# Two changes in one kernel: expert routing by an inverse permutation with a gather and a scatter per slot, and the attention's input products in three split passes

## The chip, the cores and the metric

The kernel runs as one program on one core of a Trainium2 chip. The metric is the device time of one execution in microseconds (us). TensorE (PE) does the matrix products into PSUM, VectorE (DVE), ScalarE (ACT) and GpSimd (POOL) work on SBUF (the first two also on PSUM), and the queues of SyncE (SP) and POOL issue transfers. PEld is the load of a product's stationary operand.

## The reference, cut to what matters

All stages work on x of 16 sequences of 512 tokens of 128 features. Between the stages the sum of a stage's output and its input is normalised (no scale or shift).

```python
x = norm(x + L0_attn(x))            # retention, 8 heads
# L0_ffn: one of 8 experts per token
logits = x @ Wr; probs = softmax(logits)
e = argmax(probs); p_max = max(probs)
out = p_max * (gelu(x @ W1[e] + b1[e]) @ W2[e] + b2[e])
x = norm(x + out)
# L1_attn: 8 blocks, one after the other
q, k, v = x @ Wq + bq, x @ Wk + bk, x @ Wv + bv
Q, K = elu(q) + 1, elu(k) + 1
KV = sum_over_tokens(K * v); Ksum = sum_over_tokens(K)
V = Q * KV / (Q * Ksum + eps)
x = layernorm(x + gelu(V @ Wo + bo))
x = layernorm(x + gelu(gelu(x @ Wf1 + bf1) @ Wf2 + bf2))
x = norm(x + L1_attn(x)); x = norm(x + L1_local(x))
```

## The kernel before

`program` runs eight phases, each with a barrier of all engines and a clearing of its semaphores behind it: `l0_retention`, `norm_and_route`, `l0_experts`, `gather_and_norm`, `l1_attention`, `outer_norm`, `l1_local`, `outer_norm`. Within a phase each engine has its own program, ordered as written, and semaphores tie them. x stays in SBUF in two tiles, `xw_all` and `x_all`, whose sum is normalised.

`norm_and_route` normalises 16 sequences, computes the router's logits, and then works out on DVE, in a chain of small operations, a position for each token in a list sorted by expert, in which each expert starts on a new slot of 128 rows (72 slots). The result is `place` (a position for each token) and `tile_expert` (an expert for each slot). A zeroed DRAM table `x_sorted` is written meanwhile.

`l0_experts` scatters the tokens first: 64 indirect DMAs of 128 rows on POOL (line 1983), all of which SP awaits. Then a pipeline goes over the 72 slots: SP loads a slot from `x_sorted`, PE transposes it and multiplies with the expert's two matrices (lines 2028, 2034, 2041), DVE adds biases (2062, 2067, 2074), ACT copies the expert's weights and applies GELU (2092, 2097), SP stores the slot in `y_sorted`. The expert weights are loaded at the phase's start.

`gather_and_norm` gathers the results back into token order with 64 indirect DMAs on POOL (line 2148), multiplies with `p_max` and adds the token (DVE, line 2161), and normalises; POOL's work of the norm stands between its gathers.

`l1_attention` is a software pipeline over 128 steps (8 blocks by 16 sequences): a step does the input products of one sequence and later parts of sequences up to seven steps back. Where the lag wraps a block the steps are written out (seven of 16), the rest run in a loop. Its first hidden product is done in split form (`split_matmul`, lines 44 to 46): an operand is rounded to the type float32r (`hi`), the rest kept in a second one (`lo`), and three single passes lo*hi, hi*lo, hi*hi replace one product in float32, which the trace shows as two instructions. K, Q and V (lines 293, 295, 328) are in float32. The rest for the split, `x1_lo`, is a subtraction on DVE (line 424).

Of the kernel before, what the change touches and what calls it, by code (L numbers as in the profile page):

```python
# [78 lines left out]
def l1_attention(nc, ctx, g, w):  # L79
# [130 lines left out]
    def _(sp):  # L210
# [23 lines left out]
        with sp.Fori(0, A_BLOCKS - 1) as b:  # L234
            sp.wait_ge(w_f1_split, b + 1)
            load_f1(b + 1)
            sp.wait_ge(v_mm, done(b * B + (B - 1)))
# [4 lines left out]
            load_f(b + 1)

    @block.tensor
    def _(pe):
# [12 lines left out]
        def step(blk, n):  # L258
# [26 lines left out]
            if there[6]:  # L285
                second_product(3, at - 6).then_inc(f2_mm, 1)
            if there[0]:
                if isinstance(n, int) and n == 0:
# [4 lines left out]
                pe.matmul(bank[:, KB, :], w_qkv[:, 1, :], x, start=True, stop=True).then_inc(k_mm, 1)
                pe.wait_ge(eq_done, done(at - 1))
                pe.matmul(bank[:, QB, :], w_qkv[:, 0, :], x, start=True, stop=True).then_inc(q_mm, 1)
            if there[5]:
# [36 lines left out]
    def _(act):  # L333
# [8 lines left out]
        def step(blk, n):  # L342
# [5 lines left out]
            if there[1]:  # L348
# [12 lines left out]
            if there[1]:  # L361
                act.wait_ge(q_mm, done(at - 1))
                act.wait_ge(q_done, done(at - 2))
                apart(act, g)
                act.activation(re[:, 0, :], bank[:, QB, :], ACT.Relu, bias=col("bq", b))
                act.activation(ex[:, 0, :], bank[:, QB, :], ACT.Exp, bias=col("bq", b)).then_inc(eq_done, 1)
# [38 lines left out]
    def _(dve):  # L405
# [13 lines left out]
        def step(blk, n):  # L419
            at = blk * B + n  # L420
            there = [has(blk, n, lag) for lag in range(LAST + 1)]
            if there[5]:
                dve.wait_ge(x1_hi_done, done(at - 5))
                dve.tensor_tensor(x1_lo[:, :], xw[:, seq(n, 5), :], x1_hi[:, :].bitcast(F32), ALU.subtract).then_inc(x1_split, 1)  # L424
# [22 lines left out]
            if there[2]:  # L447
                j, two = at - 2, bass.ds(seq(n, 2), 1)
                dve.wait_ge(coef, done(j))
                apart(dve, g)  # L450
                dve.reciprocal(rks[:, two], rks[:, two]).then_inc(rec, 1)
                dve.wait_ge(rec, done(j))
                dve.tensor_tensor(va[:, two], kvsum[:, two], rks[:, two], ALU.mult)
                dve.scalar_tensor_tensor(out=nva[:, two], in0=kvsum[:, two], scalar=-1.0,
                                         in1=rks[:, two], op0=ALU.mult, op1=ALU.mult).then_inc(va_done, 1)
            if there[1]:
# [1794 lines left out]
```

## Time and profile before

| | us |
|---|---|
| median of 3 runs | 3992.88 (3990.99 to 3996.99) |
| the profiled execution | 3994.43 |
| its span, first to last instruction | 3992.6 |
| PE busy in the span | 3526.3 |
| DVE busy | 3201.2 |
| ACT busy | 3005.0 |
| POOL busy | 1800.6 |

A busy time is a sum over stages with different limits. What bounds a stage is read from that stage: which engine has no idle time in it, and what the others wait for. The profiled execution took 1.55 us more than the median of the runs.

### The profile page before, as it was taken

Reading aid. Unit: us, or ns where it says so; the run is one execution under the profiler, and the core shown is the slowest. Engines: PE = TensorE matmul, PEld = TensorE weight load, DVE = VectorE, ACT = ScalarE, POOL = GpSimd, SP = SyncE. Lnnn points to the kernel's source line nnn. Section 1 sums busy time; section 2 is a strip of 40 time slices with the busy share of each in tenths; the row PEclk is TensorE's granted clock in tenths of the full one; section 3 lists DMA queues with packets and bytes.
Section 4 is the critical chain, followed back from the end, with each engine's and each line's share of the span. In section 5 each row is a group of like instructions: output and inputs, shape, how many; then the busy total and the mean of one; then the engine's idle time right before and its main releaser. Section 6 shows DMA issues by size and latency. Waiting matters only on the chain. (4 is left out here: it accounts for less than half of the span.)

```text
span 3992.6 us, 94580 instructions
## 1 busy us (share of the span) xinstructions
PE 3526.3 (88%) x25712; PEld 2417.4 (61%) x25713; DVE 3201.2 (80%) x10898; ACT 3005.0 (75%) x6251; POOL 1800.6 (45%) x2013
## 2 busy tenths in 40 slices
PE   7999609539999999999999986999998989999987
PEld 5777509415555555555555554777775567777754
DVE  6888505449989999898999976988896788988876
ACT  2333405459999999999999966999996489999934
POOL 2222260444544555454545545555552155555512
PEclk9999859769999999999999998999998999999988
DMA  1000122110000000000000000000000000000001
GB/s 32 11 11 10 50 95 63 49 32 0 9 0 9 2 7 2 7 2 7 3 6 3 3 1 24 0 0 0 0 0 12 2 5 0 0 0 0 0 0 43
DMA packets 62083, 49.57 MB, mean 12 GB/s; under 512 B 8749, under 2 KB 54770, under 8 KB 61810
## 3 DMA queue, kind: packets, MB, share of 16 engines
q1 hardware_dynamic: 57842, 39.70, 3.2%
q0 software_dynamic: 4096, 8.40, 0.7%
q14 instruction: 110, 0.90, 0.1%
q8 instruction: 35, 0.57, 0.1%
HBM read 30.24 MB, written 17.83 MB: 12 GB/s over the span
## 5 line engine op out<-in xcount | busy, mean ns | idle before, releaser
L270 PE MATMUL bank<-a_hid,a_w_f 128*128 128x512 f32 x1024 | 524.8, 595 | 0.0
L923 ACT ACTIVATE l_pb<-l_sm,l_nmx,l_rs 128x128 f32<-128x128 f32 x1024 | 495.7, 499 | 0.0
L380 ACT ACTIVATE a_hid<-bank,a_cols 128x512 f32<-128x512 f32 x512 | 348.1, 687 | 74.1 <-PE bank L46 70.7
L416 DVE TENSOR_SCALAR a_xn<-bank,a_mv,a_rstd 128x128 f32<-128x128 f32 x1024 | 347.9, 402 | 15.8 <-POOL a_rstd L500 6.5
L44 PE MATMUL bank<-a_x_lo,a_w_f_hi 128*128 128x512 f32 x512 | 341.7, 667 | 18.2 <-DVE a_x_lo L424 14.8
L500 POOL TENSOR_TENSOR a_rstd<-a_ve,a_mhalf 128x4 f32<-128x4 f32 x256 | 321.3, 1255 | 21.3
L498 POOL TENSOR_SCALAR a_ve<-a_mv 128x4 f32<-128x4 f32 x256 | 73.0, 285 | 438.1 <-DVE a_mv L75 438.1
L1025 DVE CUSTOM_DVE_ANT_0 l_sm<-bank,l_band 128x128 f32<-128x128 f32 x1024 | 234.2, 284 | 22.5 <-PE bank L796 21.2
L511 POOL TENSOR_TENSOR a_y<-a_ffo,xw_all 128x512 f32<-128x512 f32 x128 | 188.8, 1475 | 138.4 <-ACT a_ffo L386 138.3
L515 POOL TENSOR_TENSOR a_y<-a_att,xw_all 128x512 f32<-128x512 f32 x128 | 164.9, 1289 | 183.8 <-ACT a_att L398 183.8
L1016 DVE TENSOR_TENSOR l_ra<-bank,l_tab 128x512 f32<-128x512 f32 x256 | 175.5, 685 | 84.0 <-ACT l_sq L944 81.1
L70 DVE BATCH_NORM_STATS2 a_st<-bank 128x6 f32<-128x128 f32 x1024 | 226.5, 283 | 17.1 <-PE bank L255 17.0
L270 PEld LDWEIGHTS bank<-a_hid,a_w_f 128*128 128x128 f32 x1024 | 175.3, 191 | 74.1 <-issue 62.7
L1176 POOL TENSOR_TENSOR l_rs<-l_ss,l_mhalf 128x8 f32<-128x8 f32 x128 | 213.4, 1667 | 10.6
L1174 POOL TENSOR_SCALAR l_ss<-l_ss 128x16 f32<-128x16 f32 x128 | 34.0, 265 | 405.2 <-DVE l_ss L1066 405.2
L1166 POOL TENSOR_TENSOR l_rs<-l_ss,l_mhalf 128x8 f32<-128x8 f32 x128 | 210.3, 1643 | 0.0
L44 PE MATMUL bank<-l_w_qkv_lo,l_hs_hi 128*128 128x512 f32 x384 | 190.9, 497 | 21.4 <-POOL l_hs_lo L1154 21.0
L923 ACT ACTIVATION_READ_ACCUMULATOR l_pb<-l_sm,l_nmx,l_rs 128x1 f32 x1024 | 207.6, 203 | 0.0
L806 PE MATMUL bank<-l_vw,l_pt 128*64 128x64 f32 x2048 | 170.3, 226 | 39.1 <-ACT l_pt L949 37.2
L45 PE MATMUL bank<-a_x_hi,a_w_f_lo 128*128 128x512 f32 x512 | 202.6, 396 | 0.0
L46 PE MATMUL bank<-a_x_hi,a_w_f_hi 128*128 128x512 f32 x512 | 202.4, 395 | 0.0
L806 PEld LDWEIGHTS bank<-l_vw,l_pt 128*64 128x64 f32 x2048 | 138.4, 137 | 86.0 <-issue 86.0
(288 smaller groups left out, 11205.9 us busy)
## 6 DMA issues: line engine op xcount, KB each, us to landing
x_sorted<-nr_zeros SPq DMA_DIRECT2D x8, 576.0 KB, 6.6
ex_xin<-x_sorted SPq DMA_DIRECT2D x72, 64.0 KB, 1.8
y_sorted<-ex_yo SPq DMA_DIRECT2D x72, 64.0 KB, 1.6
l_xt<-in_L_attn_hidden_states SPq DMA_DIRECT2D x64, 64.0 KB, 1.8
a_w_f<-in_L_attn_Wf SPq DMA_DIRECT2D x16, 256.0 KB, 2.8
out_x<-n_xn SPq DMA_DIRECT2D x16, 256.0 KB, 2.3
ex_w<-in_L_ffn_W SPq DMA_DIRECT2D x8, 256.0 KB, 4.5
l_w_qkv<-in_L_ffn_wqkv SPq DMA_DIRECT2D x2, 768.0 KB, 4.6
```

Of the source, the lines that this page charges most:

```text
L44: pe.matmul(out, lhs[0], rhs[1], start=True, stop=False)
L45: pe.matmul(out, lhs[1], rhs[0], start=False, stop=False)
L70: last = dve.bn_stats(stats[:, c, :], x[:, c, :])
L270: return pe.matmul(bank[:, F, :], w_f2[:, f, :], hid[:, f, :], start=(f == 0), stop=(f == FT - 1))
L380: act.activation(hid[:, f, :], bank[:, H + f % 2, :], ACT.Gelu_apprx_tanh, bias=col_f1(b, f)).then_inc(h_done, 1)
L416: last = dve.tensor_scalar(dst[:, c, :], tiles(src)[:, c, :], mv[:, i, c, 0:1], rstd[:, i, c:c + 1], ALU.subtract, ALU.mult)
L500: pool.tensor_tensor(rstd[:, i, :], ve[:, i, :], mhalf[:, :], ALU.pow).then_inc(rs_s, 1)
L806: mm = pe.matmul(bank[v * L_WIN:(v + 1) * L_WIN, O, h], pt[:, half, k, v * L_WIN:(v + 1) * L_WIN], values_of[:, cc, h], start=True, stop=True)
L923: a = act.activation(pb[:, c % 2, h, :], sm[:, h, :], ACT.Exp, bias=nmx[:, h:h + 1], scale=rs[:, cc, h:h + 1], accum_out=psum[:, c % 2, h: ...
L1025: x = dve.tensor_tensor_reduce(sm[:, h, :], bank[:, S0 + r, k * P:(k + 1) * P], allowed, 1.0, MASKED * 2, ALU.add, ALU.max, mx[:, h:h + 1])
L1166: pool.tensor_tensor(rs[:, c1, 0:L_HEADS], ss[:, 0:L_HEADS], mhalf[:, 0:L_HEADS], ALU.pow).then_inc(rs_done, 1)
L1176: pool.tensor_tensor(rs[:, c, L_HEADS:], ss[:, L_HEADS:], mhalf[:, 0:L_HEADS], ALU.pow).then_inc(rsk_done, 1)
```

## The change

Route. `norm_and_route` no longer zeroes a table; SP stores the normalised tokens to DRAM (`x_tok`) as they come. From each token's position it makes row (position modulo 128) and slot number, and inverts the map with 64 products on PE: a one-hot of the row times a one-hot of the slot, weighted with the token's number and with `p_max`. The result is, for each row of each slot, the token to take (`src`), the row to write (`dst`) and the weight. `l0_experts` then gathers each slot's tokens and scatters each slot's results by indirect DMAs on POOL, in turn, and DVE applies the weight and the residual. `second_norm` (in the place of `gather_and_norm`) loads rows in order from `y_tok` and only normalises.

Attention. K, Q and V become split products; the weights are split once a block on DVE, x in each step: `x_hi` on DVE, `x_lo` on POOL. `x1_lo` moves from DVE to POOL. PE's order changes (V opens the next step, K and Q stand later), so does that of DVE and ACT.

```diff
 # l1_attention
@@ PE
+            def input_product(bk, i):
+                return split_matmul(pe, bank[:, bk, :], (w_qkv_hi[:, i, :], w_qkv_lo[:, i, :]), (x_hi[:, :], x_lo[:, :]))
+            if there[1]:
+                pe.wait_ge(kv_done, done(at - 2))
+                input_product(VB, 2).then_inc(v_mm, 1)
...
-                pe.matmul(bank[:, KB, :], w_qkv[:, 1, :], x, start=True, stop=True).then_inc(k_mm, 1)
-                pe.wait_ge(eq_done, done(at - 1))
-                pe.matmul(bank[:, QB, :], w_qkv[:, 0, :], x, start=True, stop=True).then_inc(q_mm, 1)
+                pe.wait_ge(x_split, done(at))
                 pe.wait_ge(ek_done, done(at - 1))
+                input_product(KB, 1).then_inc(k_mm, 1)
...
-                pe.matmul(bank[:, VB, :], w_qkv[:, 2, :], x, start=True, stop=True).then_inc(v_mm, 1)
+                pe.wait_ge(eq_done, done(at - 1))
+                input_product(QB, 0).then_inc(q_mm, 1)
@@ DVE
-            if there[5]:
-                dve.wait_ge(x1_hi_done, done(at - 5))
-                dve.tensor_tensor(x1_lo[:, :], xw[:, seq(n, 5), :], x1_hi[:, :].bitcast(F32), ALU.subtract).then_inc(x1_split, 1)
+            if there[0]:
+                dve.wait_ge(x_done, at + 1)
+                dve.wait_ge(v_mm, done(at - 1))
+                dve.tensor_copy(x_hi[:, :], xw[:, seq(n, 0), :]).then_inc(x_hi_done, 1)
+                if isinstance(n, int) and n == 0:
+                    dve.tensor_copy(w_qkv_hi[:, :, :], w_qkv[:, :, :]).then_inc(w_qkv_hi_done, 1)
+                    dve.tensor_tensor(w_qkv_lo[:, :, :], w_qkv[:, :, :], w_qkv_hi[:, :, :].bitcast(F32), ALU.subtract).then_inc(w_qkv_split, 1)
@@ POOL
+            if has(blk, n, 5):
+                pool.wait_ge(x1_hi_done, done(at - 5))
+                pool.tensor_tensor(x1_lo[:, :], xw[:, seq(n, 5), :], x1_hi[:, :].bitcast(F32), ALU.subtract).then_inc(x1_split, 1)
             if has(blk, n, 7):
                 rs(1, mv2_done, ve2_done, rs2_done, done(at - 7))
+            if has(blk, n, 0):
+                pool.wait_ge(x_hi_done, done(at))
+                pool.tensor_tensor(x_lo[:, :], xw[:, seq(n, 0), :], x_hi[:, :].bitcast(F32), ALU.subtract).then_inc(x_split, 1)
 # norm_and_route
@@ PE, POOL, ACT and DVE, for q in range(16)
+            for j in range(4):
+                mm = pe.matmul(bank[:, 5, 0:2 * SLOTS].rearrange("p (a t) -> p a t", a=2), in_row[:, q % 4, j, :], told[:, q % 4, :, j, :],
+                               start=(q == 0 and j == 0), stop=(q == TILES // 4 - 1 and j == 3))
+            pool.tensor_tensor(told[:, q % 4, 1, :, :], in_col[:, q % 4, :, :],
+                               g.pmax[:, 4 * q:4 * q + 4].unsqueeze(2).broadcast_to([P, 4, SLOTS]), ALU.mult).then_inc(weight_done, 1)
+            for j in range(4):
+                x = act.activation(told[:, q % 4, 0, j, :], in_col[:, q % 4, j, :], ACT.Identity, scale=number[:, 4 * q + j:4 * q + j + 1])
+            dve.tensor_tensor(in_col[:, q % 4, :, :], slot[:, :].unsqueeze(1).broadcast_to([P, 4, SLOTS]),
+                              col_f[:, four].unsqueeze(2).broadcast_to([P, 4, SLOTS]), ALU.is_equal).then_inc(col_done, 1)
+            dve.tensor_tensor(in_row[:, q % 4, :, :], lane[:, :].unsqueeze(1).broadcast_to([P, 4, P]),
+                              row_f[:, four].unsqueeze(2).broadcast_to([P, 4, P]), ALU.is_equal).then_inc(row_done, 1)
 # l0_experts
@@ POOL
-        for k in range(TILES):
-            pool.indirect_dma_start(g.x_sorted, bass.IndirectOffsetOnAxis(g.place[:, k:k + 1], 0), tok[:, k, :], None).then_inc(g.scattered, 16)
+        AHEAD = 4
+        for m in range(-AHEAD, SLOTS + 4):
+            t = m + AHEAD
+            if t < SLOTS:
+                wait_count(pool, y_done, START + t - XB + 1 if t >= XB else 0)
+                pool.indirect_dma_start(xin[:, t % XB, :], None, g.x_tok, bass.IndirectOffsetOnAxis(g.src[:, t:t + 1], 0)).then_inc(x_in[t % XB], 16)
+            t = m - 4
+            if t >= 0:
+                pool.wait_ge(y_done, START + t + 1)
+                pool.indirect_dma_start(g.y_tok, bass.IndirectOffsetOnAxis(g.dst[:, t:t + 1], 0), yo[:, t % 4, :], None).then_inc(y_out[t % 4], 16)
@@ DVE
-                dve.tensor_tensor(yo[:, slot, :], bank[:, Y[q], 0:D], ...).then_inc(y_done, 1)
+                dve.tensor_tensor(yb[:, q, :], bank[:, Y[q], 0:D], ...).then_inc(yb_done, 1)
+                dve.scalar_tensor_tensor(out=yo[:, (c - 3) % 4, :], in0=yb[:, q, :], scalar=g.weight[:, bass.ds(m - 3, 1)],
+                                         in1=xin[:, (c - 3) % XB, :], op0=ALU.mult, op1=ALU.add).then_inc(y_done, 1)
 # second_norm
@@ SP
+            sp.dma_start(y[:, n % YB, :, :], g.y_tok[n * T:(n + 1) * T, :].rearrange("(k p) d -> p k d", p=P)).then_inc(y_in[n % YB], 16)
```

How the instructions stand. The first place is PE's loop body in `l1_attention`. The first piece is of before: from the last second product of a step (`a_hid`, `a_w_f`) over K and Q to the second hidden product in split form (`a_x_lo`, `a_x_hi`).

```order
L270 MATMUL bank<-a_hid,a_w_f 128x512
L291 REGISTER_ALU
L292 REGISTER_ALU
L293 ISA
L293 MATMUL bank<-xw_all,a_w_qkv 128x512
L295 MATMUL bank<-xw_all,a_w_qkv 128x512
L264 REGISTER_ALU
L44 MATMUL bank<-a_x_lo,a_w_f_hi 128x512
L45 MATMUL bank<-a_x_hi,a_w_f_lo 128x512
L46 MATMUL bank<-a_x_hi,a_w_f_hi 128x512
```

The same stretch of the changed kernel, in which the weights `a_w_qkv_hi` and `a_w_qkv_lo` mark the input products:

```order
L274 MATMUL bank<-a_hid,a_w_f 128x512
L268 REGISTER_ALU
L44 MATMUL bank<-a_x_lo,a_w_f_hi 128x512
L45 MATMUL bank<-a_x_hi,a_w_f_lo 128x512
L46 MATMUL bank<-a_x_hi,a_w_f_hi 128x512
L302 REGISTER_ALU
L303 REGISTER_ALU
L44 MATMUL bank<-a_x_lo,a_w_qkv_hi 128x512
L45 MATMUL bank<-a_x_hi,a_w_qkv_lo 128x512
L46 MATMUL bank<-a_x_hi,a_w_qkv_hi 128x512
```

K stands behind a hidden product now, as three passes; Q has gone to the step's end and V to the start of the next step.

The second place is POOL's queue around the expert phase. Of before, from the end of `norm_and_route` to the first norm of `gather_and_norm` (x64 is 64 instructions of one kind in a row):

```order
L1606 TENSOR_TENSOR nr_shift<-nr_nmean,nr_rstd 128x4
L58 UNCONDITIONAL_BRANCH
...
L1983 DMA x_sorted<-xw_all,place_all 9216x128 x64
...
L2148 DMA x_all<-y_sorted,place_all 128x128 x12
L1604 TENSOR_TENSOR gn_rstd<-gn_ve,gn_mhalf 128x4
L1606 TENSOR_TENSOR gn_shift<-gn_nmean,gn_rstd 128x4
```

Of the changed kernel, from the same end of the norms into the expert phase:

```order
L1629 TENSOR_TENSOR nr_shift<-nr_nmean,nr_rstd 128x4
L1874 TENSOR_TENSOR nr_told<-nr_in_col,pmax_all 128x288 x16
...
L2066 DMA ex_xin<-x_tok,src_all 128x128 x9
L2070 DMA y_tok<-ex_yo,dst_all 17408x128
L2066 DMA ex_xin<-x_tok,src_all 128x128
L2070 DMA y_tok<-ex_yo,dst_all 17408x128
```

The 64 scatters ahead of the slots and the 64 gathers behind them are gone. 72 gathers and 72 scatters stand inside the slot loop, alternating after the first nine gathers, and 16 multiplications stand ahead of them.

## Rows read from the trace of the kernel before

**Rows 1.** Stages: window, length, busy PE PEld DVE ACT POOL, granted clock, transfers.
```profile
504.90:587.90 83.00, 0.31 (x1) 0.17 (x1) 0.19 (x1) 2.52 (x3) 61.73 (x64) 0.50 0.32 108
587.90:747.90 160.00, 152.99 (x1224) 146.34 (x1224) 86.78 (x216) 88.65 (x142) 0.00 (x0) 0.97 0.21 59
747.90:856.60 108.70, 17.84 (x64) 11.44 (x64) 47.98 (x225) 41.46 (x96) 81.50 (x96) 0.50 0.15 39
856.60:2387.20 1530.60, 1485.43 (x5633) 874.91 (x5634) 1371.48 (x4884) 1398.76 (x1922) 747.89 (x768) 0.99 0.02 5
2387.20:2429.40 42.20, 26.95 (x192) 22.78 (x192) 26.21 (x162) 31.64 (x80) 28.71 (x48) 0.90 0.00 1
...
2400.00:2420.00 20.00, 14.80 (x118) 12.68 (x119) 15.53 (x96) 18.71 (x48) 17.05 (x30) 1.00 0.00 1
```

**Rows 2.** The indirect DMAs by line: count, min/median/max ns; DVE's product behind the gathers.
```profile
L1983 POOL DMA_INDIRECT x_sorted<-xw_all,place_all x64: 957/962/1214, 505.8 to 585.7; - x64
...
L2148 POOL DMA_INDIRECT x_all<-y_sorted,place_all x64: 943/948/1007, 748.6 to 844.1; - x64
...
DMA to landing us min/median/max: 2.4/2.5/2.7
...
L2161 DVE SCALAR_TENSOR_TENSOR gn_y<-x_all,pmax_all,xw_all x64: 345/352/364, 751.2 to 846.7; 128x128 f32<-128x128 f32 x64
```

**Rows 3.** Timeline of PE in an attention step: start, duration, line, operation.
```profile
1502.05 1.02 PE L293 MATMUL bank<-xw_all,a_w_qkv 128*128 x2
1502.91 1.02 PE L295 MATMUL bank<-xw_all,a_w_qkv 128*128 x2
...
1504.00 0.39 PE L45 MATMUL bank<-a_x_hi,a_w_f_lo 128*128 128x512 f32 x1
1504.23 0.40 PE L46 MATMUL bank<-a_x_hi,a_w_f_hi 128*128 128x512 f32 x1
```

**Rows 4.** Timelines of ACT and DVE: starts a step apart, and the idle times between.
```profile
1511.13 0.81 ACT L360 ACTIVATE a_zz<-a_qv,a_consts,a_ksum 128x512 f32 x1
...
1519.38 0.69 ACT L380 ACTIVATE a_hid<-bank,a_cols 128x512 f32<-128x512 f32 x1 [0.44 <-PE bank L46]
...
1522.54 0.81 ACT L360 ACTIVATE a_zz<-a_qv,a_consts,a_ksum 128x512 f32 x1
...
1499.57 0.69 DVE L424 TENSOR_TENSOR a_x_lo<-xw_all,a_x_hi 128x512 fp32r<-128x512 f32 x1 [0.41 <-issue]
...
1510.95 0.69 DVE L424 TENSOR_TENSOR a_x_lo<-xw_all,a_x_hi 128x512 fp32r<-128x512 f32 x1 [0.40 <-issue]
```

**Rows 5.** Attention operations by line, over all steps: count, min/median/max ns, first and last start.
```profile
L445 DVE SCALAR_TENSOR_TENSOR a_kk<-a_ex,a_re x128: 678/1324/1731, 867.6 to 2331.5; 128x512 f32<-128x512 f32 x128
...
L476 DVE CAST a_x_hi<-xw_all x128: 411/418/657, 892.1 to 2362.0; 128x512 fp32r x72, 128x512 fp32r<-128x512 f32 x56
...
L515 POOL TENSOR_TENSOR a_y<-a_att,xw_all x128: 1262/1287/1566, 880.8 to 2352.5; 128x512 f32<-128x512 f32 x128
```

**Rows 6.** Timeline: DVE at the end of the routing, ACT in a norm.
```profile
496.12 0.68 DVE L1886 TENSOR_TENSOR nr_over<-nr_scan,nr_full 128x512 f32<-128x512 f32 x1
...
502.82 0.20 DVE L1913 CAST place_all<-nr_posf 128x64 int32<-128x64 f32 x1
...
2421.59 1.50 ACT L1691 ACTIVATE n_xn<-bank,n_shift,n_rstd 128x128 f32<-128x128 f32 x4 [0.16 <-POOL n_shift L1606]
```

**Rows 7.** Timeline: start of the expert phase, wait for its weights, first slot.
```profile
504.96 0.34 SPq L1988 DMA_DIRECT2D ex_b_rows<-in_L_ffn_b  x1
...
524.80 1.27 ACT L2092 COPY ex_w1s<-ex_w 128x512 f32 x2 [18.42 <-DMA ex_b<-in_L_ffn_b]
...
589.79 0.45 PE L2028 MATMUL bank<-ident_sb,ex_xin 128*128 128x128 f32 x1 [82.94 <-issue]
...
591.06 1.92 PE L2034 MATMUL bank<-ex_xT,ex_w1s 128*128 128x128 f32 x8
...
597.68 0.29 DVE L2074 TENSOR_TENSOR ex_yo<-bank,ex_b 128x128 f32<-128x128 f32 x1 [0.20 <-PE bank L2041]
```

More of the change, by code:

```diff
@@ L361, in step @@
             if there[1]:
[L362 to L366, printed above, removed]
+                act.activation(ex[:, 1, :], bank[:, KB, :], ACT.Exp, bias=col("bk", b)).then_inc(ek_done, 1)
             if there[3]:
@@ L370, in step @@
                 act.activation(zz[:, :], zz[:, :], ACT.Exp, bias=ln_eps_z, scale=-1.0).then_inc(z_done, 1)
+            if there[1]:
+                act.wait_ge(q_mm, done(at - 1))
+                act.wait_ge(q_done, done(at - 2))
+                apart(act, g)
+                act.activation(ex[:, 0, :], bank[:, QB, :], ACT.Exp, bias=col("bq", b))
+                act.activation(re[:, 0, :], bank[:, QB, :], ACT.Relu, bias=col("bq", b)).then_inc(eq_done, 1)
             if exps and (not isinstance(blk, int) or blk or n > 2):
@@ L446, in step @@
                                          op0=ALU.min, op1=ALU.add, accum_out=ksum[:, one]).then_inc(k_done, 1)
[L447 to L456, printed above, removed]
                 dve.wait_ge(eq_done, done(at - 1))
                 dve.tensor_scalar(ex[:, 0, :], ex[:, 0, :], 1.0, -1.0, ALU.min, ALU.add).then_inc(e_done, 1)
+            if there[4]:
+                dve.wait_ge(rs1_done, done(at - 4))
+                dve.wait_ge(u1_mm, done(at - 5))
+                norm(T1, xn1, 0, xn1_done)
+            if there[1]:
                 dve.wait_ge(k_done, done(at - 1))
@@ L463, in step @@
                 dve.tensor_scalar(rks[:, one], ksum[:, one], TINY, None, ALU.max).then_inc(coef, 1)
+                dve.wait_ge(e_done, done(at - 1))
+                dve.scalar_tensor_tensor(out=qv[:, seq(n, 1), :], in0=ex[:, 0, :], scalar=1.0, in1=re[:, 0, :],
+                                         op0=ALU.add, op1=ALU.add).then_inc(q_done, 1)
             if there[4]:
@@ L1916, in slot_loop @@
+        dve.tensor_copy(g.src[:, :], src_f[:, :]).then_inc(order, 1)
+        dve.wait_ge(order, at + 16)
+        dve.tensor_copy(g.dst[:, :], dst_f[:, :]).then_inc(order, 1)
+XB = 8
 def slot_loop(eng, step, depth):
-    for c in range(4):
+    for c in range(XB):
         step(0, c)
-    with eng.Fori(1, SLOTS // 4 - 1) as i:
-        for c in range(4):
+    with eng.Fori(1, SLOTS // XB - 1) as i:
+        for c in range(XB):
             step(i, c)
-    for c in range(4 + depth):
-        step(SLOTS // 4 - 1 + c // 4, c % 4)
+    for c in range(XB + depth):
+        step(SLOTS // XB - 1 + c // XB, c % XB)
@@ L1992, in _ @@
         sp.dma_start(b2[:, :, :].rearrange("p e f -> p (e f)"), w["b2"].rearrange("e f -> (e f)").unsqueeze(0).partition_broadcast(P)).then_inc(w_in, 16)
-        for y in y_out:
-            sp.sem_inc(y, 16)
-        sp.wait_ge(g.scattered, 16 * TILES)
-        def load(t, slot):
-            sp.dma_start(xin[:, slot, :], g.x_sorted[bass.ds(t * P, P), :]).then_inc(x_in[slot], 16)
-        for t in range(3):
-            load(t, t)
-        def step(i, c):
-            m = 4 * i + c
-            if not isinstance(i, int) or m + 3 < SLOTS:
-                if not (isinstance(i, int) and m < 1):
-                    sp.wait_ge(x_mm, m)
-                load(m + 3, (c + 3) % 4)
-            if there(i, c, 4):
-                sp.wait_ge(y_done, m + (START - 3))
-                sp.dma_start(g.y_sorted[bass.ds((m - 4) * P, P), :], yo[:, c, :]).then_inc(y_out[c], 16)
-        slot_loop(sp, step, 4)
-        for y in y_out:
-            sp.wait_ge(y, 16 * (SLOTS // 4 + 1))
     @block.tensor
@@ L2121, in gather_and_norm @@
     mh_done = sem("mh_done")
-    y_done = sem("y_done")
+    y_in = [sem("y_in%d" % k) for k in range(YB)]
     bn_done = sem("bn_done")
@@ L2130, in gather_and_norm, with _ @@
     xw_done = sem("xw_done")
-    AHEAD, taken = len(g.taken), g.taken
+    x_done = sem("x_done")
     BACK = (2, 3)
     block = ctx.enter_context(nc.Block())
+    @block.sync
+    def _(sp):
+        for n in range(B):
+            wait_count(sp, xn_done, n - YB + 1)
+            sp.dma_start(y[:, n % YB, :, :], g.y_tok[n * T:(n + 1) * T, :].rearrange("(k p) d -> p k d", p=P)).then_inc(y_in[n % YB], 16)
     @block.gpsimd
```

223 lines of the change are left out of this document (129 added, 94 removed).

## Prediction

> **What bounds the kernel now.** First the busy time by stage. The 83 us ahead of the slots hold nothing but POOL's scatters (61.73 us busy, PE 0.31); the slot loop of 160 us is PE's (152.99); the gather stage of 108.7 us is POOL's (81.50); the attention of 1530.6 us has PE busy for 1485.43, with ACT at 1398.76 and DVE at 1371.48 close behind it [rows 1]. Then the indirect DMAs by line: 64 scatters start within 505.8 to 585.7, one each 1.27 us, though 0.96 counts as busy; the gathers are as dear, and DVE's product waits for each of them [rows 2]. POOL therefore pays about 1.27 us for 128 rows, wherever they go. Last the attention's timelines. The mean of a product with a small lo operand is misleading there, since a duration holds the wait for the stream ahead; the starts tell it. Q starts 0.86 us after K: a float32 product of 512 columns keeps PE 0.86 us. The passes hi*lo and hi*hi start 0.23 us apart: a split product keeps it 0.69 [rows 3]. Over the stage the steps come each 11.59 us, (2352.5 - 880.8) / 127 [rows 5]; this holds six breaks at the loop's ends, so that a plain step is about 11.5.
>
> **Routing, +34 us.** Added behind DVE's chain are 16 groups. In each, DVE compares 288 and 512 columns with two operands in SBUF. The trace has 0.68 us for 512 [rows 6]; 288 I take at 0.45, together 1.13. POOL multiplies 288 columns; 512 take it 1.29 [rows 5], so 0.75. ACT scales four pieces of 72 columns; four of 128 take 1.50 [rows 6], so 1.35. PE makes four float32 products of 144 columns; four of 128 took 1.92 at the lower clock, 2.16 for these [rows 7], and half that at the higher one. If all overlap, ACT sets 1.35 a group; if PE stays at the lower clock, 2.16. I take 1.8, nearer to the sum of DVE and POOL, 1.88, since a two-input operation of DVE in SBUF did not run beside a POOL operation in the attention: 678 ns at the least, 1324 in the median, where POOL's 1287 ns addition lies beside it [rows 5]. 16 x 1.8 = 28.8. Ahead stand three more small DVE operations in a chain at 0.20 [rows 6], 0.6; filling the groups' pipeline 2.5 (one ACT group and one of PE); behind it five small DVE operations, 1.0; at the phase's start three more constants to issue at 0.34 [rows 7], 1.0. Sum 33.9; by the bounds 27 to 40. The stores of tokens lie under the norms, and the zeroing that goes was hidden too: both nothing.
>
> **Experts, -32.5 us.** The scatters hid the load of the weights. Phase start 504.96, first work on the weights 524.80 [rows 7]: 19.8 us, now bare, since the first eight gathers need about 10. From the first transpose to the end of the first result it took 597.68 + 0.29 - 589.79 = 8.2 us [rows 7], and the new weighting adds 0.35 [rows 2] and a semaphore: 8.7. From there POOL issues 68 pairs of a gather and a scatter, 2 x 1.27 = 2.54 each, 172.5, and four last scatters, 5.1. A landing is 2.5 [rows 2]; the barrier is 1.9 (502.82 + 0.20 to 504.96, [rows 6, 7]). Sum 19.8 + 8.7 + 172.5 + 5.1 + 2.5 + 1.9 = 210.5, against 83.0 + 160.0 = 243.0 [rows 1]. Slots are paced by POOL, where PE had 160.0 / 72 = 2.2 us. The gathers run eight slots ahead (20 us) of a latency of about 12, so PE's wait for them costs no more than POOL's pace. DVE waits for a scatter four slots back, issued four pairs (10 us) later than that slot's gather: hidden as well, with 7 us of cover.
>
> Does DVE disturb POOL's DMAs? The new product of DVE has two operands in SBUF, as the one behind the gathers has. The gathers beside it took 943 to 1007 ns, the scatters beside an idle DVE 957 to 1214 [rows 2]: nothing to see, and I add nothing. The Trainium skill, SBUF — State Buffer, section SBUF: two separate sides, warns that a DMA issued by GpSimd stalls while VectorE holds the port pair that the two share, as descriptors can't be written. By that rule each slot would lose up to the product's 0.35 us, 25 us in all; these rows don't bear it out.
>
> **Second norm, -64 us.** What is left is the work of the later norm phase, which took 42.2 us [rows 1], with loads in the place of PE's sums. I add one landing, 2.5 [rows 2]: 44.7 against 108.7.
>
> **Attention, -33 us.** PE: three products fall from 0.86 to 0.69, 0.5 us of a step that PE fills in 11.4: 10.9. ACT: 11.41 us between two of its logarithms, of which 0.44 idle [rows 4]; it keeps every operation, so its own floor is 10.97. DVE: 11.38 between two subtractions, of which 0.40 idle [rows 4], a gap at the loop's end that stays. The subtraction (0.69) goes, a cast (0.42, [rows 5]) comes: 11.1 with the product `a_kk` at its stretched 1.32, 10.5 if that runs alone at 0.68. POOL gets two subtractions of 1.29 to its two additions, 5.2 us a step in which a two-input operation of DVE may have to wait, and two such products of DVE (`a_kk` and the last of `a_qv`) stand near the additions. Bounds: no collision gives ACT's floor, 10.97, a gain of 0.53 x 128 = 68 us; two more collisions of 0.65 bring DVE to 12.4 at most if nothing gives way, but a late DVE meets an idle POOL, so I bound the loss at 0.1 a step, 13 us. I take one collision, DVE at 11.1, and 0.1 for three engines within 2% of each other: 11.2, a gain of 0.3 x 128 = 38. The split of the weights costs DVE about 0.9 a block (384 columns cast and subtracted, by rows of 512), 7 in all, of which 5 show. The early load of the weights brings nothing: their wait does not show in the steps. Sum -33.
>
> **Sum.** 33.9 - 32.5 - 64.0 - 33 = -95.6 on the profiled 3994.4: 3898.8. That execution is 1.55 us above the median, so 3898 in round numbers of the median.
>
> **The rivals.**
> - *Attention stays where it was*: the collisions of DVE with POOL's four long operations take the place of PE. For it: DVE has 3% of room at most. Then the 33 us are missing, and the split weights cost their 5: 3936.
> - *Attention reaches ACT's floor*: the subtraction that PE waited for is now made early on an idle POOL. Then the gain is 68 - 5 = 63 in the place of 33: 3868.
> - *Slots cost POOL more than two bare DMAs*: DVE's product blocks it, or waits add 0.3 us a slot. 72 x 0.35 = 25: 3923. Against it: the gathers' even pace.
> - *TensorE's clock falls in the slot loop* to the lower of its two levels (1.2 and 2.4 GHz; 0.50 and 1.00 in the rows), the one case on the far side. PE had 152.99 / 72 = 2.12 us of work a slot [rows 1], 84% of 2.54; at the lower level that is 4.25, so that PE sets the pace again. The loss is (4.25 - 2.54) x 72 = 123 us: 4021, slower. It decides from 3.9 us a slot, where the 96 us are used up. For it: the gather stage, with PE at 17.84 of 108.7, ran at 0.50. Against it: the norm phase kept 1.00 with PE busy for 14.80 of 20 us [rows 1], a smaller share than here.
>
> **How the numbers follow.** Chances: the forecast (3885 to 3912) 0.45, attention unchanged 0.23, at the floor 0.17, dearer slots 0.10, clock 0.03, others 0.02. The likeliest one gives 3898. The routing's bounds are 6 to 7 us each way; from the floor with cheap groups, 3860, to an unchanged attention with dear groups and some of the slots' cost, 3950, no more than 2 in 10 is left out. 0.2% of the time, 8 us, is about what a measurement of this kernel tells from none. Only the clock, or two bad cases at once, reach it from the wrong side: faster 0.95, same 0.01, slower 0.04.
>
> **What would show it.** In the changed profile: 16 groups of routing about 1.8 us apart; the first result of the experts 28 us after the phase's start, then indirect DMAs each 1.27 us without a break, with PE idle between slots and granted 1.00; a second norm of 45 us; attention steps at 11.2, with the idle time of PE spread over its waits and ACT nearly without any. Wrong would be: pairs of DMAs more than 2.7 us apart, or steps at 11.5 with `a_kk` or the last `a_qv` stretched beyond 1.3 us.

## The result and the profile after

The changed kernel takes 3976.66 us in the median of five runs (3971.07 to 3979.04), the kernel before 3992.88 (five runs, 3990.99 to 3996.99): a ratio of 0.9955, 95% interval 0.9940 to 0.9969. The gain is 16 us where 95 were forecast, outside the range.

The stages of the changed kernel, as windows (length; busy PE, PEld, DVE, ACT, POOL; granted clock; transfers): routing behind DVE's chain, experts, second norm, attention, outer norm, and one step of the attention.

```profile
502.80:531.05 28.25, 20.28 (x128) 17.86 (x128) 23.73 (x38) 17.46 (x64) 16.76 (x16) 0.92 0.01 1
531.05:740.00 208.95, 164.73 (x1225) 148.75 (x1225) 111.59 (x289) 91.15 (x145) 141.65 (x144) 0.93 0.22 68
740.00:781.80 41.80, 17.85 (x64) 11.45 (x64) 23.30 (x161) 32.70 (x80) 28.56 (x48) 0.50 0.35 101
781.80:2369.00 1587.20, 1473.61 (x6018) 942.75 (x6019) 1375.61 (x4901) 1406.06 (x1922) 1065.69 (x1024) 0.98 0.02 4
2369.00:2411.00 42.00, 27.57 (x192) 23.20 (x192) 26.11 (x160) 31.55 (x80) 28.64 (x48) 0.87 0.00 1
1470.00:1482.03 12.03, 11.44 (x48) 7.28 (x47) 10.72 (x40) 10.97 (x16) 8.34 (x8) 1.00 0.00 0
```

Against [rows 1] the experts fell from 83.0 + 160.0 to 209.0 us and the second norm from 108.7 to 41.8. The expert phase starts at 531.05 instead of 504.96 [rows 7]: the routing costs 26.1. Together -74.8. The attention went the other way, from 1530.6 to 1587.2, +56.6. POOL is busy there for 1066 us instead of 748, DVE and ACT for as long as before, PE for 12 us less.

In the page's costliest groups PE now waits for two others in the attention, for DVE's `a_xn` and POOL's `a_x_lo` (idle before, and who ended it, stand last):

```profile
L259 PE MATMUL bank<-ident_sb,a_xn 128*128 128x128 f32 x1024 | 167.2, 287 | 62.3 <-DVE a_xn L423 58.3
L44 PE MATMUL bank<-a_x_lo,a_w_qkv_hi 128*128 128x512 f32 x384 | 169.1, 440 | 37.3 <-POOL a_x_lo L524 33.2
```

DVE and POOL in one step of that middle, from the timeline:

```profile
1473.27 0.43 DVE L489 CAST a_x_hi<-xw_all 128x512 fp32r x1 [0.26 <-DVE xw_all L485]
...
1475.41 0.17 DVE L433 RECIPROCAL a_rks<-a_rks  x1 [0.38 <-issue]
...
1476.22 0.43 DVE L442 CAST a_x_hi<-xw_all 128x512 fp32r x1 [0.24 <-issue]
...
1479.52 1.92 POOL L530 TENSOR_TENSOR a_y<-a_ffo,xw_all 128x512 f32<-128x512 f32 x1
1479.61 0.69 DVE L465 SCALAR_TENSOR_TENSOR a_kk<-a_ex,a_re 128x512 f32<-128x512 f32 x1
...
1480.22 1.50 DVE L468 TENSOR_SCALAR a_ex<-a_ex 128x512 f32<-128x512 f32 x1
...
1487.44 0.17 DVE L433 RECIPROCAL a_rks<-a_rks  x1 [0.38 <-issue]
```

The step takes 1487.44 - 1475.41 = 12.03. DVE is busy for 10.72 of it (the last of the windows above) and idle for 1.31, and none of its idle time is ended by another engine: DVE sets the step. Its `min(e,1)-1` (L468) takes 1.50, since it ends only 0.28 behind POOL's y2 (L530), which itself takes 1.92 because `a_kk` ran first. The same rows a few steps on, where the kernel's code isn't a loop (the first 7 of a block's 16 steps are written out):

```profile
1547.79 0.13 DVE L433 RECIPROCAL a_rks<-a_rks 128x1 f32<-128x1 f32 x1
...
1548.17 0.43 DVE L442 CAST a_x_hi<-xw_all 128x512 fp32r<-128x512 f32 x1
...
1551.14 1.99 POOL L513 TENSOR_TENSOR a_rstd<-a_ve,a_mhalf 128x4 f32<-128x4 f32 x1
1551.55 0.69 DVE L465 SCALAR_TENSOR_TENSOR a_kk<-a_ex,a_re 128x512 f32<-128x512 f32 x1
...
1552.15 0.42 DVE L468 TENSOR_SCALAR a_ex<-a_ex 128x512 f32<-128x512 f32 x1
...
1558.84 0.13 DVE L433 RECIPROCAL a_rks<-a_rks 128x1 f32<-128x1 f32 x1
```

Here the step takes 11.05: no pause ahead of the reciprocal or the cast, and L468 takes 0.42. By ACT's logarithms only two distances in a block are of this kind; the others among the written-out steps, where the next weights are split, are 11.7 to 12.8. Over the whole run the reciprocal's line has register operations of DVE's sequencer in the 72 looped steps alone, and idle time that nothing else ended ("issue") just as often:

```profile
L433 DVEq FUSED_REGOPS  x72: 57/65/65, 846.4 to 2295.0; - x72
...
  issue: 45.1, 72
```

### The profile page after: what moved, and what is told of

Read it like the earlier page. It is cut to its first block and busy times, and to the rows that moved or that the text cites. A ratio compares the mean times of both kernels' runs of the same rounds, so it can differ in the third digit from the quotient of the medians.

```text
span 3969.2 us, 96085 instructions
## 1 busy us (share of the span) xinstructions
PE 3543.5 (89%) x26224; PEld 2499.7 (63%) x26225; DVE 3228.6 (81%) x10964; ACT 3019.5 (76%) x6299; POOL 2158.6 (54%) x2316
## 5 line engine op out<-in xcount | busy, mean ns | idle before, releaser
L44 PE MATMUL bank<-a_x_lo,a_w_f_hi 128*128 128x512 f32 x512 | 356.3, 696 | 1.9 <-DVE a_w_f_lo L495 1.9
L387 ACT ACTIVATE a_hid<-bank,a_cols 128x512 f32<-128x512 f32 x512 | 336.6, 686 | 3.8 <-PE bank L46 2.1
L513 POOL TENSOR_TENSOR a_rstd<-a_ve,a_mhalf 128x4 f32<-128x4 f32 x256 | 318.0, 1242 | 21.4
L519 POOL TENSOR_TENSOR a_x_lo<-xw_all,a_x_hi 128x512 fp32r<-128x512 f32 x128 | 164.3, 1283 | 303.7 <-DVE a_x_hi L489 303.7
L259 PE MATMUL bank<-ident_sb,a_xn 128*128 128x128 f32 x1024 | 167.2, 287 | 62.3 <-DVE a_xn L423 58.3
L530 POOL TENSOR_TENSOR a_y<-a_ffo,xw_all 128x512 f32<-128x512 f32 x128 | 216.7, 1693 | 2.1 <-ACT a_ffo L393 1.9
L259 PEld LDWEIGHTS bank<-ident_sb,a_y 128*128 128x128 f32 x1024 | 127.7, 141 | 135.9 <-issue 135.5
L259 PEld LDWEIGHTS bank<-ident_sb,a_xn 128*128 128x128 f32 x1024 | 113.0, 142 | 148.7 <-DVE a_xn L423 141.3
L44 PE MATMUL bank<-a_x_lo,a_w_qkv_hi 128*128 128x512 f32 x384 | 169.1, 440 | 37.3 <-POOL a_x_lo L524 33.2
```

What stands on the lines that cost most here:

```text
L44: pe.matmul(out, lhs[0], rhs[1], start=True, stop=False)
L259: mm = pe.transpose(tiles(b)[:, c, :], src[c], ident[:, :])
L387: act.activation(hid[:, f, :], bank[:, H + f % 2, :], ACT.Gelu_apprx_tanh, bias=col_f1(b, f)).then_inc(h_done, 1)
L513: pool.tensor_tensor(rstd[:, i, :], ve[:, i, :], mhalf[:, :], ALU.pow).then_inc(rs_s, 1)
L530: pool.tensor_tensor(y2[:, :], ffo[:, :], xw[:, seq(n, 6), :], ALU.add).then_inc(y2_done, 1)
```

## The experiments

A mean step below is the distance of the first and the last of ACT's 128 logarithms, over 127 (the kernel before: (2346.3 - 875.5) / 127 = 11.58; the changed one: (2325.9 - 805.4) / 127 = 11.97). Each ratio is against runs of the kernel before on the same chip.

| run | median us | ratio (95%) | mean step |
|---|---|---|---|
| e1 route only | 3921.4 | 0.9819 (0.9803 to 0.9836) | 11.58 |
| e2 attention only | 4050.6 | 1.0142 (1.0125 to 1.0159) | 11.98 |
| e3 Q in one product | 3937.6 | 0.9860 (0.9844 to 0.9877) | 11.66 |
| e4 `min` late | 3943.6 | 0.9872 (0.9856 to 0.9889) | 11.72 |
| e5 new order of DVE and POOL | 4173.7 | 1.0455 (1.0437 to 1.0472) | 13.48 |
| e6 old attention, Q in one | 3915.9 | 0.9805 (0.9789 to 0.9821) | 11.57 |
| e7 new order, no split | 3953.4 | 0.9897 (0.9881 to 0.9914) | 11.85 |
| e8 split on POOL | 3957.7 | 0.9912 (0.9896 to 0.9929) | 11.86 |
| e9 the same, `kk` early | 3917.6 | 0.9814 (0.9798 to 0.9830) | 11.58 |
| e10 changed, written out | 3910.0 | 0.9788 (0.9772 to 0.9805) | 11.45 |
| e11 e9 written out | 3885.9 | 0.9729 (0.9713 to 0.9745) | 11.32 |
| e12 e6 written out | 3908.8 | 0.9785 (0.9769 to 0.9802) | 11.51 |
| e13 only DVE written out | 3913.0 | 0.9798 (0.9782 to 0.9814) | 11.45 |
| e14 all but DVE written out | 3986.1 | 0.9978 (0.9969 to 0.9988) | 12.05 |
| e15 e11 without any loop | 3856.9 | 0.9655 (0.9639 to 0.9671) | 11.06 |

**The two parts alone (e1, e2).** The diff's hunks of `l1_attention` taken back, or only they applied.

> The new route with the attention of before. The marks in the two traces put the attention's first K at 793.2 instead of 866.9 us and its last row at 2363.7 instead of 2382.3, so the route should be worth about -74 and the new attention +55. If the two parts add: 3992.9 - 74 = 3919 (3914 to 3924). Rival, the attention is slow because of what the route leaves behind (its start, its memory): then this run's attention is slow too and the time stays near 3977.

> The new attention with the route of before. If the parts add: 3992.9 + 55 = 4048 (4042 to 4053), steps of 12.03 us in the attention's middle. Rival as for the first run: then near 3993 - 33 = 3960, as the prediction had it for the attention alone.

The route alone is worth 3921.4 - 3995.7 = -74, the attention alone costs +55, on the same chip. The parts add; the question is the attention alone.

**DVE's stretched product (e3, e4).** e3 drops L468:

```diff
-                dve.tensor_scalar(ex[:, 0, :], ex[:, 0, :], 1.0, -1.0, ALU.min, ALU.add).then_inc(e_done, 1)
...
-                                         op0=ALU.add, op1=ALU.add).then_inc(q_done, 1)
+                                         op0=ALU.min, op1=ALU.add).then_inc(q_done, 1)
```

> The changed kernel, with the two DVE products that make Q (min(e,1)-1, then +1+relu) written as one, min(e,1)+relu, as K's is; the rounding differs in the last bit. Theory A, DVE sets the step (10.75 busy and 1.31 of its own semaphore pauses make 12.05, the step is 12.03), 1.41 of it the stretched first product beside POOL's addition y2: without it DVE has 10.6, so ACT or PE take over at 11.0 to 11.2; gain 0.85 to 1.0 on most of 128 steps, 3865 to 3895. Theory B, POOL sets it (the products of PE wait for x_lo, 33 us, and the transposes for a_rstd through a_xn, 58 us; POOL's queue holds both): DVE only waits more, the step stays at 12.0, 3977 (3965 to 3980).

e4 keeps both products and moves them behind `x1`:

```diff
                 dve.tensor_scalar(xw[:, k, :], bank[:, T1, :], col("ln1_s", b), ...).then_inc(x1_done, 1)
+            if there[1]:
+                dve.tensor_scalar(ex[:, 0, :], ex[:, 0, :], 1.0, -1.0, ...).then_inc(e_done, 1)
+                dve.scalar_tensor_tensor(out=qv[:, seq(n, 1), :], ...).then_inc(q_done, 1)
```

> The changed kernel, no work left out: min(e,1)-1 and the sum of Q stand behind x1, where POOL has had its y1 and idles 2.5 us. Theory A: the product falls from 1.41 to 0.34, the pause between x1 and its cast (0.26) is filled, one of about 0.25 between the two products comes: DVE 10.9 to 11.0, step 11.0 to 11.3, 3875 to 3905. Theory A2, any place behind y2 only moves the collision to y1: step 11.8 to 12.0, 3950 to 3977. Theory B: 3977.

Both are faster, so POOL isn't the bound (theory B), but by about two fifths of what A expected. In e3 the collision only moved: Q's product, 0.68 in the changed kernel, now meets y1. That accounts for its step: 12.03 - 1.41 (L468 gone) + 1.08 (Q's product stretched) = 11.70, against 11.71 in the middle.

```profile
1479.96 1.28 POOL L532 TENSOR_TENSOR a_y<-a_att,xw_all 128x512 f32<-128x512 f32 x1 [0.74 <-ACT a_att L405]
1480.02 1.76 DVE L478 SCALAR_TENSOR_TENSOR a_qv<-a_ex,a_re 128x512 f32 x1
```

In e4 nothing of DVE is stretched, and it waits for PE instead, at a step of 11.81:

```profile
1469.60 0.49 PE L44 MATMUL bank<-a_x_lo,a_w_qkv_hi 128*128 128x512 f32 x1
...
1473.64 0.60 PE L259 MATMUL bank<-ident_sb,a_xn 128*128 128x128 f32 x4
...
1474.55 0.81 DVE L480 TENSOR_SCALAR xw_all<-bank,a_cols 128x512 f32 x1 [0.89 <-PE bank L259]
...
1479.38 0.43 DVE L442 CAST a_x_hi<-xw_all 128x512 fp32r x1 [0.24 <-issue]
...
1480.00 1.28 POOL L526 TENSOR_TENSOR a_x_lo<-xw_all,a_x_hi 128x512 fp32r<-128x512 f32 x1
...
1481.40 0.49 PE L44 MATMUL bank<-a_x_lo,a_w_qkv_hi 128*128 128x512 f32 x1
```

These rows close a ring, in which each waits for the one before it: from PE's K over the transposes to x1 on DVE 4.95, from x1 through DVE's queue to the next x cast 4.83, from the cast over POOL's `x_lo` to the next K 2.02, together 11.80. DVE's pauses at the loop's head (0.37) and ahead of the cast (0.24) lie in this ring. The stretched product was thus not the whole of it.

**Another order (e5).** DVE: both casts together, `kk` ahead of the second norm's product, V's product behind it, Q behind `x1`; POOL: `x_lo` ahead of `rs2`.

> The changed kernel with Q in one product as in the third run, and DVE and POOL in another order: x cast right behind x1 cast, POOL's x_lo ahead of rs2, stats of the second norm behind the casts, kk ahead of the second norm's product (clear of y2), reciprocal and va, nva around x1 (they fill the pause before its cast), Q behind x1 (clear of y1). Theory C, made from the third and fourth runs: once DVE's stretched product is gone, the step is held by the ring PE transposes, x1 on DVE, its queue to x cast, POOL's x_lo, PE's K (in the fourth run DVE idles 0.89 for PE, and K starts 0.1 after x_lo). Here x_lo comes about 2 us earlier, so the ring opens, and DVE has 10.2: step 10.9 to 11.2, 3840 to 3875. Theory D: three engines with about 10.9 us each cannot interleave below 11.7 whatever the order: 3925 to 3945.

A clear miss: 13.1 a step, and 14.7 in every third. My order put V's product (0.54 when alone) exactly beside y2, and what hangs on it (O's product, `att`, y1) came late:

```profile
1484.02 1.26 POOL L531 TENSOR_TENSOR a_y<-a_ffo,xw_all 128x512 f32<-128x512 f32 x1
1484.05 1.52 DVE L460 TENSOR_SCALAR a_qv<-a_zz,a_nva,a_va 128x512 f32<-128x512 f32 x1
...
1488.50 1.29 POOL L535 TENSOR_TENSOR a_y<-a_att,xw_all 128x512 f32<-128x512 f32 x1 [3.21 <-ACT a_att L405]
```

**What bounded the old attention, and what the order costs (e6, e7).** e6 applies e3's diff to the old attention; e7 is the changed kernel with float32 input products:

```diff
-                return split_matmul(pe, bank[:, bk, :], (w_qkv_hi[:, i, :], w_qkv_lo[:, i, :]), (x_hi[:, :], x_lo[:, :]))
+                return pe.matmul(bank[:, bk, :], w_qkv[:, i, :], xw[:, seq(n, lag), :], start=True, stop=True)
```

> The new route, the attention of before, Q in one product: DVE loses 0.34 us of its 11.58 (10.67 busy and 0.91 of pauses). If PE bounds that attention (four second products and four float32 products of 0.86, four split ones of 0.69, four groups of transposes of 0.44: 11.38, the step is 11.43), nothing changes: 3921 (3913 to 3925). If DVE did, the time falls by 0.3 x 128 = 38: 3883.

> The changed kernel in its new order, with x1_lo on POOL, but with the input products in float32 as before: no x cast, no x_lo. Theory A: DVE 12.03 - 0.43 - 0.24 = 11.36 or a little less if the collision falls elsewhere, PE 11.38 and tied with it: step 11.4 to 11.6, 3920 to 3945: the new order as such costs little, and the split takes more from DVE than it gives PE. Rival, the new order and x1_lo on POOL do the harm: step 11.8 to 12.0, 3960 to 3977.

In e6 0.34 us less on DVE gave nothing measurable over e1 (the intervals overlap). In the loop e1's steps take 11.41 and 11.71 in turn; in e6 the short ones stay and the long ones fall to 11.55. So DVE alone did not bound the attention before. e7's 3953 lies between its two theories; its steps in the loop take 11.63 to 11.88, 11.75 in the mean against 11.56 before: the order, with `x1_lo` on POOL, costs 0.19 a looped step, the split another 0.28.

**The split on POOL (e8, e9).** e6 with the three passes, POOL casting and subtracting into two alternating buffers; e9 also has `kk` ahead of the first norm's product.

```diff
+                pool.tensor_copy(x_hi[:, half, :], xw[:, seq(n, 0), :]).then_inc(x_hi_done, 1)
+                pool.tensor_tensor(x_lo[:, half, :], xw[:, seq(n, 0), :], x_hi[:, half, :].bitcast(F32), ALU.subtract).then_inc(x_split, 1)
```

> The sixth run's kernel (new route, attention's order of before, Q in one product) with the input products in three passes after all, but nothing of their split on DVE: POOL casts x and subtracts at the head of its step, in two alternating buffers (so the inner loop takes two steps a turn, 8 steps straight and 8 in the loop), where it idles 2.45 us after y1; x1_lo stays on DVE. PE has 10.87 us of products, ACT 10.97, DVE 11.26 with kk stretched beside y2 and more if the cast or x_lo meets DVE's Q or x1 cast. Theory A/C (DVE had no room, the order of before had its waits hidden): step 11.2 to 11.4, 3890 to 3916. Theory D (no interleaving below 11.7 once x goes through POOL): 3940 to 3955.

> As the run before it, with kk ahead of the first norm's product, so that it is clear of POOL's y2: DVE 11.26 - 0.6 = 10.7. Theory A/C: ACT's 10.97 is what is left, step 11.0 to 11.2, 3865 to 3890. If kk meets another POOL operation there, no gain on the run before it (within 8).

Both missed. In e8 DVE's x1 cast takes 1.50 instead of 0.42 beside POOL's new subtraction, in every second step. e9's mean step is no better than the old attention's, but its steps are of two kinds, ACT's logarithm being 11.00 apart inside a turn of the inner loop and 11.73 across its end:

```profile
1473.96 0.81 ACT L370 ACTIVATE a_zz<-a_qv,a_consts,a_ksum 128x512 f32 x1
1484.96 0.81 ACT L370 ACTIVATE a_zz<-a_qv,a_consts,a_ksum 128x512 f32 x1
1496.69 0.81 ACT L370 ACTIVATE a_zz<-a_qv,a_consts,a_ksum 128x512 f32 x1
```

That, and the two kinds of steps in the changed kernel's own trace, made theory E: the loop.

**The loop written out (e10 to e12).**

```diff
-    HEAD = LAST
+    HEAD = B
...
-            with eng.Fori(HEAD, B) as n:
-                step(b, n)
```

> The changed kernel, nothing but the loop over steps 8 to 16 of a block written out as code (the loop over blocks stays). In its trace 7 of 16 steps are written out already, and there DVE has 9.71 busy and 1.06 of pauses where the looped ones have 10.75 and 1.31: no pause at the step's head (0.38 in the loop), none ahead of the x cast (0.24), and the product for Q takes 0.34 and not 1.41, since kk then meets rs1 and not y2. Their steps come each 11.05, the looped ones each 12.03. Theory E: the loop's pauses, which lay behind PE before, are now on DVE's path and put its product beside y2. Then all steps come at 11.05 to 11.2, with 7 breaks of 2 to 4: 128 x 11.1 + 20 = 1440 against 1585: 3976 - 145 = 3832 (3815 to 3860). Theory A (the collision belongs to the order, and the steps at 11.05 only to what stands behind a block's break): 12.0 again away from the breaks, 3950 to 3977.

> The ninth run's kernel with the steps written out likewise. Its written-out steps come each 10.96 to 11.05, ACT's 10.97, every second one in the loop 11.77, and a turn into the loop costs some 5 us. Theory E: 128 x 11.05 + 7 x 3 = 1435, against 1480: 3917 - 45 = 3872 or less (3825 to 3875). Theory A: 3900 to 3917.

> The sixth run's kernel (float32 input products, PE bound) with the steps written out: PE's 11.38 to 11.41 a step remains, the turns into and out of the loop go: 128 x 11.41 + 20 = 1480 against 1497: 3916 - 17 = 3899 (3885 to 3905). Were the loop the bound and not PE, 11.05 and 3850.

The changed kernel gains 67 us by this alone, the old attention 7 (17 were expected): there the steps away from a block's end are all 11.41 without the loop, where the looped ones of e6 are 11.41 and 11.55 in turn. In the middle of a block e10's steps come at 11.03, as E had it:

```profile
1443.57 0.80 ACT L361 ACTIVATE a_zz<-a_qv,a_consts,a_ksum 128x512 f32<-128x512 f32 x1
1454.60 0.80 ACT L361 ACTIVATE a_zz<-a_qv,a_consts,a_ksum 128x512 f32<-128x512 f32 x1
1465.62 0.80 ACT L361 ACTIVATE a_zz<-a_qv,a_consts,a_ksum 128x512 f32<-128x512 f32 x1
```

My times for e10 and e11 were still too low: I had too little for the ends of the blocks, and set 128 steps against the whole attention, which holds some 55 us more (1587.2 against 128 x 11.97 = 1532).

**Whose loop (e13, e14).** The same, for one engine or for the others:

```diff
-        block_loop(dve, step)
+        block_flat(dve, step)
```

> The changed kernel, only DVE's steps 8 to 16 of a block written out, PE, ACT and POOL in their loops. Theory E (DVE's own pauses are what the step is made of): steps near 11.1 to 11.2 as with all written out, 3910 to 3925. Rival E2 (the turns of the other engines count as much, the ring goes through all four): half of the gain or less, 3940 to 3977.

> The reverse: PE, ACT and POOL written out, DVE in its loop. Theory E: 12.0 as in the changed kernel, 3960 to 3980. Rival E2: half of the gain or more, 3910 to 3945.

DVE written out alone gives all of it, the other three nothing (12.04 in the middle, 10 us slower than the changed kernel and 6 above what I had allowed). In e13, with PE, ACT and POOL in their loops, ACT's steps are 10.89 apart:

```profile
1443.88 0.80 ACT L374 ACTIVATE a_zz<-a_qv,a_consts,a_ksum 128x512 f32 x1
1454.77 0.80 ACT L374 ACTIVATE a_zz<-a_qv,a_consts,a_ksum 128x512 f32 x1
```

and DVE's product is past before y2 takes hold:

```profile
1459.46 0.69 DVE L474 SCALAR_TENSOR_TENSOR a_kk<-a_ex,a_re 128x512 f32<-128x512 f32 x1
...
1460.07 0.42 DVE L477 TENSOR_SCALAR a_ex<-a_ex 128x512 f32<-128x512 f32 x1
...
1460.10 1.52 POOL L539 TENSOR_TENSOR a_y<-a_ffo,xw_all 128x512 f32<-128x512 f32 x1 [0.28 <-ACT a_ffo L402]
```

**No loop at all (e15).** e11 with the loop over the blocks written out too.

> The eleventh run's kernel (split on POOL, steps written out, 3886) with the loop over blocks written out as well. If the block's end is the turn of its loop (DVE waits 3.05 us for nothing that the profile shows, ACT 2.07), some 3 to 4 us a block go, 7 x 3.5 = 25: 3861 (3850 to 3870). If it is the split of the weights and their wait, nothing changes: 3880 to 3890. Slower, if so much code is fetched too late: above 3900.

This version beats both kernels and is 138 us faster than before. Its steps are 10.95 apart, but for one of 13.2 in a block.

```profile
1453.98 0.81 ACT L362 ACTIVATE a_zz<-a_qv,a_consts,a_ksum 128x512 f32<-128x512 f32 x1
1464.93 0.81 ACT L362 ACTIVATE a_zz<-a_qv,a_consts,a_ksum 128x512 f32<-128x512 f32 x1
```

## Why the prediction was wrong, point by point

**What bounds the kernel now** held for POOL in the scatters and gathers, and in the main for PE in the attention: without the loop the old attention keeps 11.41 (e12). In the loop PE was not alone. The next distance behind the 11.38 between two subtractions [rows 4] is 11.72, so that 11.55 is the mean, and PE's first pass behind the subtraction starts 0.14 after its end:

```profile
1511.79 0.51 PE L44 MATMUL bank<-a_x_lo,a_w_f_hi 128*128 128x512 f32 x1
...
1522.67 0.69 DVE L424 TENSOR_TENSOR a_x_lo<-xw_all,a_x_hi 128x512 fp32r<-128x512 f32 x1 [0.40 <-issue]
...
1523.50 0.49 PE L44 MATMUL bank<-a_x_lo,a_w_f_hi 128*128 128x512 f32 x1
```

So the loop's pause was already a part of what PE waited for.

**Routing**, +33.9 forecast, +26.1 measured. A group takes 1.44 us and not 1.8: DVE sets it with its two comparisons, of which the first is stretched from 0.46 (in the first group) to 0.92, and POOL's product lies under them.

```profile
522.53 0.92 DVE L1984 TENSOR_TENSOR nr_in_col<-nr_slot,nr_col_f 128x288 f32<-128x288 f32 x1
...
523.97 0.92 DVE L1984 TENSOR_TENSOR nr_in_col<-nr_slot,nr_col_f 128x288 f32<-128x288 f32 x1
```

**Experts**, -32.5 forecast, 209.0 - 243.0 = -34.0 measured. The first result stood 26.5 us behind the phase's start (forecast 28.5). From there POOL issued nearly without a break, at 1.29 each: (732.5 - 557.8) / 135; the clock stayed at 0.99. That the sum comes so close is in part luck: 136 DMAs were left and not 140, and the end behind the last issue took 7.5 where 5.7 stand in the sum, so that terms of 2 us cancel.

```profile
L2066 POOL DMA_INDIRECT ex_xin<-x_tok,src_all x72: 941/968/1209, 531.8 to 720.3; - x72
...
L2070 POOL DMA_INDIRECT y_tok<-ex_yo,dst_all x72: 967/987/1092, 559.0 to 732.5; - x72
```

Against [rows 2] the gathers take 20 ns more in the median, the scatters 25; that DVE's new product is the cause isn't shown. The stall of such DMAs of which the Trainium skill warns (SBUF — State Buffer, section SBUF: two separate sides), there for as long as VectorE runs in a mode that takes two ports, doesn't show here beside this product of 0.35 us.

**Second norm**, -64 forecast, 41.8 - 108.7 = -66.9 measured.

**Attention**, -33 forecast, +56.6 measured. This is the step that failed, and in it the sentences on DVE: "a gap at the loop's end that stays", "a late DVE meets an idle POOL, so I bound the loss at 0.1 a step", and the choice of one collision, DVE at 11.1. PE and ACT were right: PE has room now, and e15, with Q in one product and the split on POOL, runs at 10.95 a step (ACT's floor was put at 10.97); from the attention's first load to the outer norm's first sums it takes 1466 us against 1533 before, 67 less, where the rival "reaches ACT's floor" had 68 ahead of the weights.

DVE was not right. Its 11.1 started from the shorter kind of step; from the mean of 11.55, less the subtraction (0.69) and with the cast (0.43), it is 11.29. To that come these parts, as means over the looped steps: the new pause ahead of the x cast 0.24, and that between x1 and its cast 0.26, which the old order had filled; the collision, no longer at `a_kk` (1.42 to 0.60) but at L468 (0.34 to 1.41), 0.25 more; x1's cast at 0.43 instead of 0.34, 0.09; the reciprocal, now at the head, 0.09. The sum is 0.93; the norms' products give back 0.17 of it (2.64 to 2.55, and 0.08 of idle ahead of one), which makes 12.05, against 12.03 measured. The sign of being wrong named `a_kk` or the last `a_qv`; what was stretched is the product between them.

That it is DVE's loop that decides is shown by e13 and e14. How it does so is read from e13's rows. There DVE has 9.65 busy and 1.25 idle in a step of 10.90, of which 0.67 waits for PE: so much room. In the loop the pauses at the head (0.38), behind the reciprocal (0.11 more) and ahead of the x cast (0.24) take 0.73, all of that room, and in that place in the step L468 lies beside y2, 1.07 more, for which there is no room: 10.90 - 0.67 + 0.73 + 1.07 = 12.03. The old kernel had the pause at the head of its looped steps too, in all 44.9 us on L424: 0.40 in most of its 72, and 3.1 at each of six turns of the loop over the blocks. Most of it lay behind PE, but not all: its looped steps took 11.55 where 11.41 stood without the loop. I had seen that gap of 0.40 [rows 4] and counted it as neutral, and had bounded the collisions' worst case at 12.4, close to what came, only to dismiss it by an argument without a row.

That the two engines take turns is in the rows: L468 ends 0.28 behind y2, y2 is late by `a_kk`'s length, in e3, e5 and e8 another operation is stretched as soon as it lies beside a POOL operation of 1.3. The Trainium skill says it as a rule (the same page and section): VectorE and GpSimd share one port pair of SBUF under an exclusive lock, which the one that starts first holds for its whole instruction. The rows agree but for who is held up: y2 starts 0.09 ahead of `a_kk` by the profile, and in the written-out step POOL's L513 starts 0.41 ahead of it (1551.14), and yet `a_kk` takes its 0.69 and those two take longer, 1.92 instead of 1.28 and 1.99 instead of 1.23. Starts on POOL are rough, which may explain the first and hardly the second.

The rival "attention stays where it was" named this mechanism, but stopped at PE's old pace. There was no reason to stop there: once DVE is the slowest engine, it can be slower than PE was.

What stays open: that the pauses alone put L468 beside y2 was not tested, as they were not taken away apart from the loop, and e4's ring, in which they also lie, was not run written out. And of a block's end: by ACT's logarithms a block of 16 steps takes 185.9 us in e10 (1301.9 to 1487.8), where 16 x 11.03 are 176.5; e15 shows that for e11's version most of it is the turn of the block loop, as its time fell by 29 us without it; for e10's own split of weights on DVE that wasn't run.

## What to carry to other kernels

An engine's cost in a loop is its work, plus the pauses of its own queue (loop head, register operations, its own semaphores), plus what it loses where its operations lie beside POOL's; a pause that hides behind today's bound counts in full when the change takes that bound away. Here the three together gave 12.03. So before work is moved to DVE or POOL, lay out one looped step of both in order of time and see which two-input product comes to lie beside which POOL operation. And where one kernel has the same step both looped and written out, compare the two in one trace first, before the change already, and take more than one pair of rows: 11.41 against 11.41 and 11.71 in turn stood in the profile of before, 11.05 and 12.03 in that of the changed kernel.

## What the runs showed of the hardware

- A turn of the loop leaves DVE of the changed kernel idle for 0.38 us ahead of the first operation and 0.24 ahead of the x cast, in whose line register operations stand; written out (e10), both are gone. Going from one block to the next, DVE of e10 stood idle for 2.8 to 3.1 us, six times, for nothing that the profile shows; in e15, without that loop, it does not.
- The cost is that engine's own here: DVE alone out of its loop gained 64 us (e13), PE, ACT and POOL out of theirs nothing (e14).
- So much straight code did no harm: the 128 written-out steps of e15 are 10.95 apart, but for one in a block.
